# Experts in 224 tiles instead of 256, three stages in one unrolled program per engine, and attention steps sorted by time offsets

### What is the reference?

```python
h = tok(x)                       # softmax-weighted sum over chunks of 16 tokens
n = layernorm(h)
u, v, z = conv_module(n)         # each: layernorm, projection, silu, 3-tap conv + skip
q4 = rotary(z * gamma + beta)    # quad_q, lin_q, quad_k, lin_k
quad = square(relu(quad_q @ quad_k.T / 64)) @ [u, v]   # inside groups of 64 tokens
lin  = lin_q @ (lin_k.T @ [u, v]) / 512
gated = (quad_u + lin_u) * v * sigmoid(u * (quad_v + lin_v))
h = h + n + conv_module(gated)   # n is the residual of the attention
y = layernorm(h)
top_w, top_i = top_k(softmax(y @ Wr), 6)     # 64 experts, weights normalised to 1
routed = sum over the 6: top_w * (silu(y @ Wg[e]) * (y @ Wu[e])) @ Wd[e]
shared = the same with 2 experts for every token
out = h + shared + routed + y
```

### What was edited?

- The plan counts in halves of 64 rows. An expert has whole tiles of 128 rows, and a rest of at most 64 rows goes as one half into a mixed tile, which holds halves of two experts. There are 224 tiles, 32 of them mixed, in 56 groups; each of the first 32 groups has three plain tiles and one mixed one. The zeroed rows behind an expert are 64, not 128.
- For a mixed tile the two halves are kept in two buffers that are zero in the other half, and gate/up and down are two matmuls each, accumulated. ScalarE's copy of the turned rows, and VectorE's of the hidden rows, become three operations.
- The order of the steps of stage 2 comes from one list of times for a batch, and a start for each batch, 40 us apart, all sorted together. Layer norm's "variance plus eps" moves from GpSimd to VectorE; the root of the first norm comes in two operations, and the residual becomes a step of its own (`r`).
- Stages 2, 3 and 4 share one block and have no hardware loops. SyncE waits for the scatters with semaphores, then loads expert rows; the combine waits for the stores in the same manner. GpSimd's small addition (`e_spare`) in each group is gone.
- The combine has 8 buffers, not 4.

Buffers are shared (`wide`, `arena`, PSUM banks), and most of the steps themselves are only moved in the file.

```diff
-BLOCKS = -(-(-(-(N * K + NE * (P - 1)) // P)) // 4) * 4
+HP = P // 2
+GR = 4
+HALVES = -(-((N * K + NE * (HP - 1)) // HP) // (4 * GR)) * (4 * GR)
+BLOCKS = HALVES // 2
+NG = BLOCKS // GR
+NMIX = NE // 2
...
-                eng.dma_start(xs[bass.ds(row, P), :], zeros[:, :]).then_inc(tailed, 16)
+                eng.dma_start(xs[bass.ds(row, HP), :], zeros[:, :]).then_inc(tailed, 16)
...
-    for i in range(B + 4):
-        for stage, step in ORDER:
-            b = i - (stage - 1)
-            if not 0 <= b < B:
-                continue
-            fn = stages.get(stage, {}).get(step[0])
-            if fn is not None:
-                fn(b, b % 2, *([int(step[1:])] if step[1:] else []))
+    for _, b, stage, step in SEQUENCE:
+        fn = stages.get(stage, {}).get(step[0])
+        if fn is not None:
+            fn(b, b % 2, *([int(step[1:])] if step[1:] else []))
...
+START = [0.0, 40.4, 79.8, 119.9, 159.7, 199.8, 239.1, 279.8]
+STEPS = {
+    (1, "a"): 7.62, (1, "n"): 9.95, (1, "r"): 16.12, (1, "m"): 32.05, (1, "c"): 38.24, (2, "a0"): 48.41,
...
+SEQUENCE = sorted((START[b] + at, b, stage, step) for b in range(B) for (stage, step), at in STEPS.items())
...
-            def plus_eps(n, b):
-                pool.wait_ge(aggr[n], b + 1)
-                nc.gpsimd.tensor_tensor(ve[n][:, 0:TJ], mv[n][:, :, 1], eps[:, :], ALU.add).then_inc(var_eps[n], 1)
...
+            if n == 0:
+                nc.vector.tensor_scalar(ve[0][:, TJ:], mv[0][:, :, 1], 1.0 + EPS, EPS * EPS, ALU.mult, ALU.add)
+            nc.vector.tensor_scalar(ve[n][:, 0:TJ], mv[n][:, :, 1], EPS, None, ALU.add).then_inc(var_eps[n], 1)
...
+    def all_routed(eng):
+        eng.wait_ge(shared_add, B)
+        eng.wait_ge(weighed, B)
+        for q in range(2):
+            eng.wait_ge(scattered[q], 16 * TJ * K * (B // 2))
...
-                nc.gpsimd.tensor_tensor(spare[:, :], ident[0:1, 0:1], ident[0:1, 0:1], ALU.add).then_inc(carried, 1)
...
+            if is_mixed(g):
+                sp.dma_start(xb[lo, q, GR - 1, :], xs[bass.ds(rows[GR - 1], HP), :]).then_inc(loaded[q], 16)
+                sp.dma_start(xb[hi, q, GR - 1, :], xs[bass.ds(rows[GR], HP), :]).then_inc(loaded[q], 16)
...
+                    if is_mixed(g) and t == GR - 1:
+                        nc.tensor.matmul(out, xA[:, q, :], gu[:, bass.ds(es[t] * (2 * F), 2 * F)],
+                                         start=True, stop=False)
+                        mm = nc.tensor.matmul(out, xB[:, q, :], gu[:, bass.ds(es[t + 1] * (2 * F), 2 * F)],
+                                              start=False, stop=True)
...
+            n = (GR - is_mixed(g)) * P
+            nc.scalar.activation(xT[:, q, 0:n], psX[:, 0:n], ACT.Copy).then_inc(rows_copied, 1)
+            if is_mixed(g):
+                nc.scalar.activation(xA[:, q, lo], psX[:, n:n + HP], ACT.Copy).then_inc(rows_copied, 1)
+                nc.scalar.activation(xB[:, q, hi], psX[:, n + HP:n + P], ACT.Copy).then_inc(rows_copied, 1)
...
-        NB = 4
+    NB = 8
```

More of the change, by code:

```diff
@@ L294, in plan @@
     msk = sb("p_masked_int", [P, NE], I32)
-    padded = sb("p_padded", [P, NE])
-    ends, starts, shift = sb("p_ends", [P, NE]), sb("p_starts", [P, NE]), sb("p_shift", [P, NE])
+    full, more = sb("p_full_rows", [P, NE]), sb("p_has_rest", [P, NE])
+    ends, rests = sb("p_ends", [P, NE]), sb("p_rest_ends", [P, NE])
+    starts, shift = sb("p_starts", [P, NE]), sb("p_shift", [P, NE])
     zero_e = sb("p_zero_e", [P, NE])
+    rest0 = sb("p_rest_from", [P, 1])
     first = sb("p_first", [P, HB])
-    cmp = sb("p_cmp", [P, HB, NE])
-    te, tr, valid, sh = (sb("p_" + n, [P, HB]) for n in ("te", "tr", "valid", "sh"))
+    cmp, cmp2 = sb("p_cmp", [P, HB, NE]), sb("p_cmp_rest", [P, HB, NE])
+    te, te2, tr, valid, sh, rest = (sb("p_" + n, [P, HB]) for n in ("te", "te_rest", "tr", "valid", "sh", "is_rest"))
     tails = sb("p_tails", [1, NE], I32)
-    zeros = sb("p_zeros", [P, ROW])
+    zeros = sb("p_zeros", [HP, ROW])
     teb = sb("p_te_bcast", [P, HB, P])
-    er = sb("p_te_row", [1, BLOCKS])
-    pk = sb("p_packed", [1, BLOCKS // 4])
+    er = sb("p_te_row", [1, HALVES])
+    pk = sb("p_packed", [1, 2 * NMIX + NG - NMIX])
     made, chain, turned, tails_ok, tailed = (sem("p_made"), sem("p_step"), sem("p_turned"), sem("p_tails_ok"),
@@ L339, in on_dve @@
[L339 to L344, removed]
-        step(nc.vector.tensor_reduce(te[:, :], cmp[:, :, :], AX.X, ALU.add))
+        step(nc.vector.tensor_copy(full[:, :], msk[:, :]))
@@ new lines, in on_dve @@
+        step(nc.vector.tensor_tensor_scan(ends[:, :], full[:, :], zero_e[:, :], 0.0, ALU.add, ALU.add))
+        step(nc.vector.tensor_tensor(more[:, :], cnt[:, :], full[:, :], ALU.is_gt))
+        step(nc.vector.tensor_tensor_scan(rests[:, :], more[:, :], zero_e[:, :], 0.0, ALU.add, ALU.add))
+        step(nc.vector.tensor_scalar(rest0[:, :], ends[:, NE - 1:NE], float(ALONE * P), None, ALU.max))
+        step(nc.vector.tensor_scalar(rests[:, :], rests[:, :], float(HP), rest0[:, 0:1], ALU.mult, ALU.add))
@@ new lines, in on_dve @@
+        step(nc.vector.tensor_tensor(starts[:, :], ends[:, :], full[:, :], ALU.subtract))
+        step(nc.vector.tensor_tensor(shift[:, :], region[:, :], starts[:, :], ALU.subtract))
+        step(nc.vector.tensor_tensor(cmp[:, :, :], by_expert(ends[:, :]), by_half(first[:, :]), ALU.is_le))
+        step(nc.vector.tensor_reduce(te[:, :], cmp[:, :, :], AX.X, ALU.add))
+        step(nc.vector.tensor_tensor(cmp2[:, :, :], by_expert(rests[:, :]), by_half(first[:, :]), ALU.is_le))
+        step(nc.vector.tensor_reduce(te2[:, :], cmp2[:, :, :], AX.X, ALU.add))
@@ L346, in on_dve @@
+        step(nc.vector.tensor_scalar(rest[:, :], first[:, :], rest0[:, 0:1], None, ALU.is_ge))
+        step(nc.vector.scalar_tensor_tensor(out=te[:, :], in0=rest[:, :], scalar=-float(NE), in1=te[:, :],
+                                            op0=ALU.mult, op1=ALU.add))
+        step(nc.vector.tensor_tensor(te[:, :], te[:, :], te2[:, :], ALU.add))
         step(nc.vector.tensor_copy(teb[:, :, :], te[:, :].unsqueeze(2).to_broadcast([P, HB, P])))
@@ L354, in on_dve @@
+        step(nc.vector.tensor_tensor(cmp2[:, :, :], by_expert(ends[:, :]), by_half(rest[:, :]), ALU.mult))
+        step(nc.vector.tensor_tensor(cmp2[:, :, :], cmp2[:, :, :], by_expert(shift[:, :]), ALU.add))
+        step(nc.vector.tensor_tensor(cmp[:, :, :], cmp[:, :, :], cmp2[:, :, :], ALU.mult))
         step(nc.vector.tensor_reduce(sh[:, :], cmp[:, :, :], AX.X, ALU.add))
-        step(nc.vector.tensor_tensor(tr[:, :], first[:, :], sh[:, :], ALU.subtract))
+        step(nc.vector.tensor_scalar(rest[:, :], rest[:, :], 0.0, None, ALU.is_equal))
@@ L362, in on_dve, with alone @@
[L362 to L368, removed]
+        def alone(row):
+            return row[:, 0:2 * ALONE].rearrange("p (t o) -> p t o", o=2)[:, :, 0]
@@ new lines, in shared, with mixed @@
+        def shared(row):
+            return row[:, 2 * ALONE:HALVES].rearrange("p (t o) -> p t o", o=2)
+        def mixed(table, width):
+            return table[:, 0:NMIX * width].rearrange("p (g n) -> p g n", n=width)
+        MA = NMIX * (GR - 1)
+        whole = psP[:, :]
+        nc.vector.tensor_copy(mixed(tile_eb[:, :], GR)[:, :, 0:GR - 1],
+                              alone(whole)[:, 0:MA].rearrange("p (g n) -> p g n", n=GR - 1)).then_inc(planned, 1)
+        nc.vector.tensor_copy(tile_eb[:, NMIX * GR:], alone(whole)[:, MA:]).then_inc(planned, 1)
@@ new lines, in on_dve @@
+        for h in range(2):
+            r = slice(h * HP, (h + 1) * HP)
+            nc.vector.tensor_copy(mixed(tile_eb[r, :], GR)[:, :, GR - 1], shared(psP[r, :])[:, :, h])\
+              .then_inc(planned, 1)
+        rows = psP2[0:1, :]
+        nc.vector.tensor_copy(mixed(tile_row[0:1, :], GR + 1)[:, :, 0:GR - 1],
+                              alone(rows)[:, 0:MA].rearrange("p (g n) -> p g n", n=GR - 1)).then_inc(planned, 1)
+        nc.vector.tensor_copy(mixed(tile_row[0:1, :], GR + 1)[:, :, GR - 1:], shared(rows)).then_inc(planned, 1)
@@ new lines, in on_dve @@
+        nc.vector.tensor_copy(tile_row[0:1, NMIX * (GR + 1):], alone(rows)[:, MA:]).then_inc(planned, 1)
+        step(nc.vector.tensor_scalar(er[0:1, :], psP[0:1, 0:HALVES], float(NE - 1), None, ALU.min))
+        e3 = alone(er[0:1, :])[:, 0:MA].rearrange("p (g n) -> p g n", n=GR - 1)
+        e4 = alone(er[0:1, :])[:, MA:].rearrange("p (g n) -> p g n", n=GR)
+        e2 = shared(er[0:1, :])
+        pairs, threes, fours = pk[0:1, 0:NMIX], pk[0:1, NMIX:2 * NMIX], pk[0:1, 2 * NMIX:]
+        for packed, es, count in ((pairs, e2, 2), (threes, e3, GR - 1), (fours, e4, GR)):
+            step(nc.vector.tensor_copy(packed, es[:, :, count - 1]))
+            for m in range(count - 2, -1, -1):
+                step(nc.vector.scalar_tensor_tensor(out=packed, in0=packed, scalar=float(NE), in1=es[:, :, m],
+                                                    op0=ALU.mult, op1=ALU.add))
@@ L375, in on_pe @@
```

(285 more changed lines are left out.)

1526 lines of the change are left out of this document (633 added, 893 removed), and 18 rows, old and new, of tables (ORDER, STEPS).

### What does the profiler show before the change?

One profiled execution on the slowest core, in us unless ns is written; L12 is line 12 of the kernel. 1 busy time (PEld: TensorE's weight loads), 2 busy tenths in 40 slices (PEclk: granted clock), 3 DMA queues, 4 the chain that ended last, 5 costly groups with the idle time before them and its releaser, 6 DMA issues. The chain is left out here.

```text
span 1117.5 us, 19530 instructions
## 1 busy us (share of the span) xinstructions
PE 848.0 (76%) x3918; PEld 561.9 (50%) x3919; DVE 703.1 (63%) x1955; ACT 553.4 (50%) x1139; POOL 742.8 (66%) x850
## 2 busy tenths in 40 slices
PE   6999999994677877878788750487777777777366
PEld 3555555552344444544455430366666666666255
DVE  3999999997878777587775450143444444444165
ACT  4777777772655746647455420133333333333165
POOL 3999999997101376586757777077777777777600
PEclk9999999997688989889889875699999999999678
DMA  5344343430000010111111789144434344343186
GB/s 204 116 148 129 134 150 114 149 113 0 1 1 0 11 47 31 42 40 34 49 37 47 288 306 184 45 112 108 109 103 111 101 106 110 101 113 100 45 302 225
DMA packets 88502, 116.28 MB, mean 104 GB/s; under 512 B 13840, under 2 KB 59280, under 8 KB 87440
## 3 DMA queue, kind: packets, MB, share of 16 engines
q1 hardware_dynamic: 69520, 82.99, 24.6%
q0 software_dynamic: 14336, 30.57, 8.0%
q10 hardware_dynamic: 4608, 2.30, 1.0%
HBM read 78.57 MB, written 37.22 MB: 104 GB/s over the span
## 5 line engine op out<-in xcount | busy, mean ns | idle before, releaser
L1257 POOL DMA_INDIRECT ys<-e_out,e_dest x256 | 247.0, 965 | 71.7 <-issue 66.0
L957 POOL DMA_INDIRECT xs<-scatter_rows,r_slot_int x192 | 198.3, 1033 | 65.3 <-issue 54.6
L208 POOL TENSOR_TENSOR x_weighted<-x_T,x_exp 128x512 f32<-128x512 f32 x128 | 162.8, 1272 | 28.5 <-ACT x_exp L200 28.5
L1282 PE MATMUL ps_eG<-arena,e_rows_T 128*128 x512 | 131.6, 401 | 27.5 <-issue 23.8
L162 PE MATMUL ps_logit<-x_T,tok_wT_sb 128*128 128x512 f32 x256 | 131.7, 597 | 0.0
L1318 ACT ACTIVATE e_silu<-ps_eG 128x256 f32<-128x256 f32 x128 | 49.2, 384 | 164.2 <-PE ps_eG L1282 163.8
L1282 PEld LDWEIGHTS ps_eG<-arena,e_rows_T 128*128 128x128 f32 x512 | 94.9, 195 | 53.7 <-issue 42.7
L1369 DVE TENSOR_TENSOR e_dest<-e_place,e_off 128x4 int32<-128x4 f32 x64 | 10.9, 170 | 160.0 <-DMA ys<-e_out,e_dest 160.0
L154 PEld LDWEIGHTS ps_xT<-ident,x_in 128*128 128x128 f32 x512 | 64.6, 142 | 76.4 <-issue 75.9
L180 ACT ACTIVATE x_T<-ps_xT 128x512 f32<-128x512 f32 x128 | 76.5, 597 | 53.2 <-PE ps_xT L154 53.2
L170 PE MATMUL ps_logit<-x_max_bias,x_minus 128*128 128x512 f32 x192 | 98.5, 595 | 0.9 <-ACT x_max_bias L187 0.9
(11 more groups left out here) (206 smaller groups left out, 1758.4 us busy)
## 6 DMA issues: line engine op xcount, KB each, us to landing
x_in<-in_x SPq DMA_DIRECT2D x32, 1024.0 KB, 5.3
e_rows<-xs SPq DMA_DIRECT2D x256, 70.0 KB
c_rows<-ys SPq DMA_DIRECT2D x16, 768.0 KB, 6.0
arena<-in_gu SPq DMA_DIRECT2D x4, 2048.0 KB, 20.8
arena<-in_down SPq DMA_DIRECT2D x4, 1024.0 KB, 22.9
ys<-e_out,e_dest POOLq DMA_INDIRECT x256
xs<-scatter_rows,r_slot_int POOLq DMA_INDIRECT x192, 2.5
xs<-p_zeros SPq DMA_DIRECT2D x32, 70.0 KB
```

Of the source, the lines that this page charges most:

```text
L208: nc.gpsimd.tensor_tensor(xe[:, v % R, :], xT[:, v, :], ex[:, v % R, :], ALU.mult)\
L957: nc.gpsimd.indirect_dma_start(out=xs, out_offset=bass.IndirectOffsetOnAxis(ap=sli[:, q, k:k + 1], axis=0), in_=rows[:, q, k // K, :], in_ ...
L1257: pool.indirect_dma_start(out=ys, out_offset=bass.IndirectOffsetOnAxis(ap=dest[:, q, n:n + 1], axis=0), in_=yb[:, q, n, :], in_offset=None ...
L1282: mm = nc.tensor.matmul(psG[2 * q + m][:, n * 2 * F:(n + 1) * 2 * F], xT[:, q, (2 * m + n) * P:(2 * m + n + 1) * P], gu[:, bass.ds(es[n] * ...
```

### What were the times without the change?

| what | us |
|---|---|
| median of three runs | 1116.37 (1112.57 to 1117.66) |
| profiled execution, its own time | 1119.29 |
| its span, first to last instruction | 1117.5 |
| PE busy | 848.0 (76%) |
| DVE busy | 703.1 (63%) |
| POOL busy | 742.8 (66%) |
| ACT busy | 553.4 (50%) |

### What did the forecast say?

The prediction gave each stage its own limit: step order in attention, GpSimd's stores in the expert stage, reads in the combine. Gains of 20 + 9 + 39 + 7 = 75 us gave 1041 us, between 1010 and 1070.

### What happened to the run time?

New time over old: 0.9357, so faster.

The changed kernel took 1043.96 us (median of 4 runs, 1042.92 to 1045.81) against 1116.71 us: a ratio of 0.9357, with a 95% interval of 0.9329 to 0.9385. By the two intervals a difference made in this way is good to some 4 to 6 us.

A forecast was written before the change was run, and what follows sets the result against it.

The forecast's parts named there:

- expert stage: Expert stage, paced by GpSimd's indirect stores: 56 groups instead of 64, 291 us for 330 us, 39 us less.
- a group of four plain tiles: Expert stage: each of 24 plain groups takes 5.06 us.
- Mixed groups: Expert stage: 32 groups at 5.3 us each, from two added matmul pairs on TensorE (some 0.7 us) plus register loads.
- Attention: Attention and routing: a batch every 40 us instead of 45, one GpSimd step fewer per layer norm; 20 us less.
- The way to the other side: Attention: fixed order stalls in-order engines, 57 us a batch instead of 45, 84 us more, ending at 1125 us; slower given 0.03.
- Between the stages: From last scatter to expert loads: SyncE waits for the scatters directly, 9 us less.
- Combine: Final combine stage, 57 us with four buffers: eight buffers gain about 7 us.
- the sum of 75 us: Whole kernel: gains of 20 + 9 + 39 + 7 us, giving 1041 us.

### Why was the prediction right in its sum, and where it was wrong?

**The main cause.** The largest part of the gain, 36.5 us, is in the expert stage, where the tiles go in groups of four. GpSimd sends four indirect stores a group, one every 1.26 us, whatever the tiles hold, and so sets the pace of every group without a mixed tile; 56 groups instead of 64 are shorter by their count. The forecast was 39 us; the time from first to last store fell from 330.5 to 294.0 us. Shown from the other side: with eight groups of empty tiles added back, and nothing else changed, the kernel took 43 us more. In the forecast, a group of four plain tiles costs 5.06 us; the trace has 5.05 to 5.06 us.

**Mixed groups: right price, wrong cause.** The forecast put a group with a mixed tile at 5.3 us, from two more matmul pairs on TensorE and some register loads. It took 5.43 us on average, and SyncE, which issues the loads, paced it: five row numbers to read and five DMAs to issue take it 5.36 us in the group shown and 5.48 us on average. With the range checks on those numbers left out, and TensorE's work as it was, the mixed groups fell to 5.11 us on average and the kernel to a ratio of 0.9249 to before, some 10.5 us less. TensorE's added work came as forecast, 0.7 us (3.98 us busy in a plain group, 4.69 us in a mixed one). The step that failed is that this work sets the group's time: 4.69 us is less than the 5.05 us of GpSimd's four stores.

**Attention: 20 us predicted, 17.6 us to the last counter update and 21.2 us to the last scatter.** The forecast said that no engine is full and that the order of the steps makes the waits. A batch starts every 41.0 us now, for 45.5 us before, near the 40 us that the new list of times asks for. The term itself is not what its numbers give: half of 7 x 5.8 us is 20 us, but batches of 45 and 40 us differ by 5 us, which would be 17.5 us. The order alone is not all of it: with the old order put back, and the layer norms as in the change, 11 us were lost and a batch took 44.4 us. What the rest came from is open. The norm's operation that moved from GpSimd to VectorE is one candidate; with the residual step of a batch listed right behind its norm, that operation can't be told from nothing (1083.9 us with it back on GpSimd, 1082.9 us with it on VectorE). What it is worth in the old order was not tried. TensorE's mean granted clock from 375 to 560 us also went with the batch time: 0.90 before, 0.96 with the change, 0.93 with the old order, 0.86 with the residual early. No run tells whether the clock made the batches shorter or followed them.

**The way to the other side was real.** The forecast's worst case was a fixed order that stalls the in-order engines, at 57 us a batch. Its price was added wrongly: 84 us more than before, with the other gains of 55 us kept, is 1145 us; the 1125 us add the 84 us to a sum that already has attention 20 us shorter. One step, the residual, listed 6 us earlier in each batch's times, made a batch 47.5 us long and the kernel 40 us slower, which is more than half of what the whole change brings.

**Between the stages: 9 us predicted, 3.8 us found, and 2.9 us of them given back.** The forecast let SyncE wait for the scatters of token rows, and put nothing for the zeroing of the rows behind each expert's last, nor for a longer way to the first store. SyncE waited for the zeroed rows: SyncE and ScalarE issue them one at a time from 645.7 to 680.3 us, the last land at 682.1 us, and the last scatter had been issued at 674.4 us. Then the first store took 18.0 us from the first load instead of 15.1 us: 0.9 us more until TensorE's first matmul, with five loads to issue for a mixed group instead of four, and 2.0 us more from there to the store, with a mixed tile in the first group. That the loads of the first three groups are 5.4 us apart is not the reason: without the range checks they were 4.6 and 4.0 us apart, and the stretch was still 18.0 us. That more zeroing queues or an earlier start would help was not tried.

**Combine: 7 us predicted, 13.1 us found**, the term that was mis-sized. Eight buffers are worth 8.1 us: with four, the combine took 51.9 us instead of 43.8 us. The other 5 us, and 3.1 us at the boundary ahead of the combine, came with the program without loops and blocks, which the forecast had put at nothing there; no run tried that alone.

So the sum of 75 us met the measured 73 us by luck as much as by its steps: a miss of about 8 us ahead of the first store and one of about 9 us in and ahead of the combine cancelled.

Two readings of the Trainium skill stand beside these. Its page "Perfetto Trace Analysis" (DMA Instruction, SWDGE) says that the interval shown for a DMA from GpSimd ends when its descriptors are written, not when the data has moved. The trace agrees: the stores show 0.96 us, and VectorE, which needs them landed, is released in the chain of waits by pieces of 2.24 us, from a store's issue to its landing. Its page "DMA: Bandwidth & Descriptors" (Specifications) gives about 358 GB/s as the limit of one core to its HBM. The trace does not agree: in the combine of the changed kernel 403 GB/s were moved from 1003 to 1034 us, with the DMA engines busy all the time, and the measurement decides. The stage's mean of 336 GB/s, for 258 GB/s before, has its beginning and its end in it (240 GB/s up to 1003.25 us, 148 GB/s from 1034 us on); in between, no DMA engine is left idle that more reads in flight could fill.

### What carries over to other kernels?

Where one engine issues a fixed number of instructions a group, count groups first: cutting the groups by an eighth cut the stage by 11%. When work is made finer, price the engine that issues it too: here a register read and its range check, on an engine that computes nothing, decided 10 us. In a hand-made order for in-order engines, a step's worth is its place: try it before it is trusted, since one residual listed 6 us too soon undid half of the change.

### What did the runs show of the hardware that was not expected?

- A row number read by SyncE is not cheap: the load of four or five took 0.3 to 1.2 us, each number 0.25 us of register instructions with the range check, and a DMA's issue 0.33 us (128 rows) to 0.48 us (64 rows). Without the checks the stage ran 10.5 us shorter.
- A read of 768 KB took 10.1 us (median) with eight buffers and 5.7 us with four, and the stage was still 8 us shorter with eight: latency of one read is no measure of what a deeper queue brings. With eight, the DMA engines moved 403 GB/s for 31 us; with four, 336 GB/s from 1004 to 1040 us.
